# A transformer layer on eight cores: attention's closing barrier out, scatter paced by the shared stage, down weights split by inner dimension

## The edit

The barrier goes: each engine waits for just what it needs. The loads of Wo's first inputs (`atn`, and the residual rows `xb`) are issued within attention. Each scatter waits for a unit of the shared stage (unit 7 + n for tile n). The down weights are laid out so that part 4 holds the first half of the inner dimension for all 2048 columns and part 5 the second; before, part 4 held columns 0 to 1023. Part 4 is then read by the four `down(b, q, 0)` alone and freed behind them. The shared down weights are cast to bfloat16 in DRAM during attention and loaded from there at the tail (2 x 2 MB read in place of 2 x 4 MB). The residual rows of the tail have six buffers in place of four, and two are loaded during the experts.

```diff
@@ buffers @@
+    swdb = spill("swdb", [2 * 128, 8192], BF16)
...
-    x1b = [nc.alloc_sbuf_tensor_at(f"x1b{i}", [128, 2048], F32,
-                                   offset=(WO3 + 2 * 16384 if i < 2 else hT_OFF) + (i % 2) * 8192)
-           for i in range(4)]
+    x1b = [nc.alloc_sbuf_tensor_at(f"x1b{i}", [128, 2048], F32, offset=o) for i, o in enumerate(
+        (P3_OFF + 57344, TOP64 + 49152, WO3 + 32768, WO3 + 40960, hT_OFF, hT_OFF + 8192))]
...
-        def end_phase(e, k):
-            e.drain().then_inc(phase_end, 1)
-            e.wait_ge(phase_end, 5 * k)
@@ tensor_program @@
-            end_phase(pe, 1)
...
+            pe.wait_ge(ve_cp, 2 * NU)
             att_transpose(0, 0)
             att_transpose(0, 1)
...
             def down(b, q, hf):
-                if hf == 0 and q % 2 == 0:
-                    pe.wait_ge(d_w[4 + q // 2], 16 * (b + 1))
+                if q == 0:
+                    pe.wait_ge(d_w[4 + hf], 16 * (b + 1))
                 if hf == 0 and b:
                     pe.wait_ge(ac_bd, 4 * (b - 1) + q + 1)
                 for i in range(4 * hf, 4 * hf + 4):
                     mm = pe.matmul(DB[q][:], acb[b % 2][:, i * 128:(i + 1) * 128],
-                                   wsl[4 + q // 2][:, i * 1024 + (q % 2) * 512: i * 1024 + (q % 2) * 512 + 512],
+                                   wsl[4 + hf][:, i % 4 * 2048 + q * 512: i % 4 * 2048 + (q + 1) * 512],
                                    start=(i == 0), stop=(i == NFC - 1))
                 if hf == 1:
                     mm.then_inc(pe_bd, 1)
+                elif q == 3:
+                    mm.then_inc(pe_bh, 1)
...
                     for i in range(NFC):
                         pe.matmul(tail_bank(n, q),
                                   act_sh[:, i * 2048 + n * 128: i * 2048 + (n + 1) * 128],
-                                  wsl[q // 2][:, i * 1024 + (q % 2) * 512: i * 1024 + (q % 2) * 512 + 512],
+                                  wsl[i // 4][:, i % 4 * 2048 + q * 512: i % 4 * 2048 + (q + 1) * 512],
                                   start=(i == 0), stop=False)
@@ scalar_program @@
-            end_phase(ac, 1)
...
+            ac.wait_ge(d_cs, 64)
             load_shared(0)
             load_shared(1)
+            for i in range(3):
+                ac.wait_ge(d_at[i], 16 * ((NU - i + 2) // 3))
+            for i in range(4):
+                ac.wait_ge(d_z[i], 16 * ((NB - i + 3) // 4))
             evict_att(0, 0)
             evict_att(0, 1)
@@ sync_program @@
             for u in range(NU):
                 if u:
                     store_att(u - 1)
+                if u == 56:
+                    sp.wait_ge(pe_av, 48 * NCH)
+                    sp.dma_start(out=rwb[:], in_=rw.partition_broadcast(128)).then_inc(d_rwb, 16)
+                    for n in range(3):
+                        load_xb(n)
...
             store_att(NU - 1)
-            for i in range(3):
-                sp.wait_ge(d_at[i], 16 * ((NU - i + 2) // 3))
-            end_phase(sp, 1)
...
-            sp.dma_start(out=rwb[:], in_=rw.partition_broadcast(128)).then_inc(d_rwb, 16)
-            load_xb(0)
-            load_xb(1)
-            load_xb(2)
...
             load_block(2)
             load_block(3)
+            load_x1(0)
+            load_x1(1)
             for b in range(NB):
...
             sp.wait_ge(pe_bu, 2 * NB)
-            for n in range(4):
-                sp.dma_start(out=x1b[n][:], in_=x1_sp[n * 128:(n + 1) * 128, :]).then_inc(d_x1b[n], 16)
+            for n in range(2, 6):
+                load_x1(n)
...
@@ gpsimd_program @@
+                elif u <= 24:
+                    i = u // 4 - 5
+                    po.dma_start(out=swdb[i * 128:(i + 1) * 128, :].rearrange("p (a x) -> p a x", x=2048),
+                                 in_=swd[i * 128:(i + 1) * 128, :].rearrange("p (a x) -> p a x", x=2048)
+                                 ).then_inc(d_cd, 16)
...
+            po.wait_ge(d_at[1], 16 * 20)
+            po.wait_ge(d_at[2], 16 * 20)
+            for n in range(NMY):
+                if n % 4 == 0:
+                    u = NU - 4 + n // 4
+                    po.wait_ge(d_at[u % 3], 16 * (u // 3 + 1))
+                if n >= 2:
+                    po.wait_ge(pe_at, 2 * (n - 2) + 2)
+                po.dma_start(out=atn[n % 2][:], in_=at_sp[n * 128:(n + 1) * 128, :]).then_inc(d_atn[n % 2], 16)
+
             for i in range(4):
                 po.wait_ge(d_z[i], 16 * ((NB - i + 3) // 4))
             po.wait_ge(d_cs, 64)
             for i in range(2):
                 po.wait_ge(d_cv[i], 16 * 24)
-            end_phase(po, 1)
-
-            for n in range(NMY):
-                if n >= 2:
-                    po.wait_ge(pe_at, 2 * (n - 2) + 2)
-                po.dma_start(out=atn[n % 2][:], in_=at_sp[n * 128:(n + 1) * 128, :]).then_inc(d_atn[n % 2], 16)
-
             po.wait_ge(ve_rt, 29)
             for n in range(NMY):
+                po.wait_ge(pe_u, 7 + n)
                 po.wait_ge(d_hsc[n % 4], 16 * (n // 4 + 1))
...
                     if k < 4:
                         po.wait_ge(pe_bg if k % 2 == 0 else pe_bu, 2 * (b - 1) + k // 2 + 1)
+                    elif k == 4:
+                        po.wait_ge(pe_bh, b)
                     else:
-                        po.wait_ge(pe_bd, 4 * (b - 1) + 2 * (k - 3))
+                        po.wait_ge(pe_bd, 4 * b)
...
+            po.wait_ge(d_cd, 32)
             for k in range(2):
                 load_part(NB, k)
                 po.dma_start(out=wsl[k][:].rearrange("p (a x) -> p a x", x=2048),
-                             in_=swd[k * 128:(k + 1) * 128, :].rearrange("p (a x) -> p a x", x=2048)
+                             in_=swdb[k * 128:(k + 1) * 128, :].rearrange("p (a x) -> p a x", x=2048)
                              ).then_inc(d_sd, 16)
@@ host @@
     def down_rows(w):
-        return np.asarray(w, dtype=np.float32).reshape(NFC, 128, 2, 1024).transpose(2, 1, 0, 3).reshape(2, 128, 8192)
+        return np.asarray(w, dtype=np.float32).reshape(2, 4, 128, 2048).transpose(0, 2, 1, 3).reshape(2, 128, 8192)
```

More of the change, by code:

```diff
@@ L215, in build_nc @@
             for i in range(4)]
-    al = mkalloc("p5", start=TOP64 + 32768 + 16384)
+    al = mkalloc("p5", start=TOP64 + 57344, limit=TOP64 + 60416)
     dg = [al(f"dg{i}", (128, 128), BF16) for i in range(4)]
@@ L254, in sem @@
             return stack.enter_context(nc.semaphore(name))
-        phase_end = sem("phase_end")
         d_id = sem("d_id"); ve_init = sem("ve_init")
@@ L273, in build_nc @@
         d_wo = sem("d_wo"); d_rt = sem("d_rt"); po_z = sem("po_z")
-        d_cs = sem("d_cs")
+        d_cs = sem("d_cs"); d_cd = sem("d_cd")
         d_cv = [sem(f"d_cv{i}") for i in range(2)]
@@ L293, in build_nc @@
         pe_bg = sem("pe_bg"); pe_bu = sem("pe_bu"); ac_bs = sem("ac_bs"); ve_ba = sem("ve_ba")
-        pe_ba = sem("pe_ba"); ac_ba = sem("ac_ba")
+        pe_bh = sem("pe_bh"); pe_ba = sem("pe_ba"); ac_ba = sem("ac_ba")
         pe_bd = sem("pe_bd"); ac_bd = sem("ac_bd")
@@ L299, in build_nc @@
         d_eb = [sem(f"d_eb{i}") for i in range(4)]
-        d_x1b = [sem(f"d_x1b{i}") for i in range(4)]
-        d_out = [sem(f"d_out{i}") for i in range(4)]
+        d_x1b = [sem(f"d_x1b{i}") for i in range(6)]
+        d_out = [sem(f"d_out{i}") for i in range(6)]
         pe_z = sem("pe_z"); ve_z = sem("ve_z"); ve_bn5 = sem("ve_bn5"); ve_mv5 = sem("ve_mv5")
         ac_s5 = sem("ac_s5"); ve_s5 = sem("ve_s5"); ac_o = sem("ac_o"); ve_dg = sem("ve_dg")
-        def end_phase(e, k):
-            e.drain().then_inc(phase_end, 1)
-            e.wait_ge(phase_end, 5 * k)
         def tensor_program(pe):
@@ L699, in scalar_program @@
                 ac.wait_ge(ve_s5, n + 1)
-                ac.activation(x1b[n % 4][:], x1b[n % 4][:], AF.Identity, bias=s[:, 5:6],
+                ac.activation(x1b[n % 6][:], x1b[n % 6][:], AF.Identity, bias=s[:, 5:6],
                               scale=s[:, 1:2]).then_inc(ac_o, 1)
@@ L748, in vector_program @@
                                      rcp[u % 2][:, s:s + 1], None, ALU.mult).then_inc(ve_att, 1)
-            end_phase(ve, 1)
             def shared_mult(u):
@@ L901, in vector_program @@
             for n in range(NMY):
-                x, s, v, bs = x1b[n % 4], sc5[n % 2], mv5[n % 2], bst5[n % 2]
-                ve.wait_ge(d_x1b[n % 4], 16 * (n // 4 + 1))
+                x, s, v, bs = x1b[n % 6], sc5[n % 2], mv5[n % 2], bst5[n % 2]
+                ve.wait_ge(d_x1b[n % 6], 16 * (n // 6 + 1))
                 for q in range(4):
@@ L986, in store_att, with load_xb @@
                              in_=att_t[u % 3][:].rearrange("p (s x) -> p s x", x=128)).then_inc(d_at[u % 3], 16)
+            def load_xb(n):
+                if n >= 3:
+                    sp.wait_ge(d_x1s[n % 3], 16 * (n // 3))
+                    sp.wait_ge(ve_h, n - 2)
+                sp.dma_start(out=xb[n % 3][:], in_=xmine[n * 128:(n + 1) * 128, :]).then_inc(d_xb[n % 3], 16)
```

(26 more changed lines are left out.)

## The computation

```python
q, k, v = x @ Wq, x @ Wk, x @ Wv                    # rope on q and k
attn = softmax(q @ k.T / sqrt(128))                 # 16 heads, S = 8192
x = layernorm(x + (attn @ v) @ Wo)
h = rmsnorm(x)
probs = softmax(h @ router_w); topv, topi = top_k(probs, 2); topv /= sum(topv)
moe = sum over the 2 experts e: topv_e * ((silu(h @ w_gate[e]) * (h @ w_up[e])) @ w_down[e])
sh = (silu(h @ sw_gate) * (h @ sw_up)) @ sw_down
x = layernorm(x + moe + sh)                         # D = 2048, F = SF = 1024
```

## The kernel as it stood

| | |
|---|---|
| time, median of 3 runs | 4308.82 us (4301.21 to 4313.58) |
| profiled execution, its own time | 4306.65 us |
| span of its slowest core | 4305.1 us (cores 4257.0 to 4305.1) |
| PE busy in the span | 4040.6 us (94%) |
| ACT, DVE, POOL busy | 2474.0, 753.0, 363.1 us |
| granted TensorE clock, mean | 0.986 |
| from 2720 to 2752 us | PE busy 26.66 of 32 us, granted clock 0.80 |
| from 3259 to 4060 us (experts) | PE busy 754.95 of 801 us, granted clock 0.98 |
| from 4120 to 4180 us (end of the experts, start of the tail) | PE busy 40.06 of 60 us, granted clock 0.83 |
| from 4180 to 4305 us (tail) | PE busy 108.52 of 125 us, granted clock 0.95 |

### Its profile

One profiled execution on the slowest core, in us unless ns is written; L12 is line 12 of the kernel. 1 busy time (PEld: TensorE's weight loads), 2 busy tenths in 40 slices (PEclk: granted clock), 3 DMA queues, 4 the chain that ended last, 5 costly groups with the idle time before them and its releaser, 6 DMA issues.

```text
span 4305.1 us, 76737 instructions; the slowest of 8 cores (4257.0 to 4305.1 us)
## 1 busy us (share of the span) xinstructions
PE 4040.6 (94%) x30520; PEld 2336.4 (54%) x31066; DVE 753.0 (17%) x1595; ACT 2474.0 (57%) x2036; POOL 363.1 (8%) x426
## 2 busy tenths in 40 slices
PE   5999999999999999999999999798999999999988
PEld 2444445666666666666666666444444444444433
DVE  1433664000000000000000000244100000000025
ACT  2332003999999999999999999343101211221212
POOL 0000000000000000000000000000202222222221
PEclk9999999999999999999999999899999999999999
DMA  8995215954564343534342333444655466455178
GB/s 211 251 262 176 83 55 153 141 93 83 104 123 79 69 84 64 120 68 84 64 84 44 65 64 65 158 176 163 207 159 176 130 206 198 166 163 167 40 210 308
DMA packets 245321, 571.97 MB, mean 133 GB/s; under 512 B 154224, under 2 KB 183024, under 8 KB 217712
## 3 DMA queue, kind: packets, MB, share of 16 engines
q0 software_dynamic: 65744, 297.43, 30.3%
q1 hardware_dynamic: 167712, 194.10, 14.5%
q10 hardware_dynamic: 11520, 75.50, 5.6%
HBM read 937.32 MB, written 242.48 MB: 274 GB/s over the span
## 4 chain that ended last, share of the span: by engine, by line
PE 87%; DMA 6%; issue 4%; ACT 2%; DVE 1%; POOL 0%; another core or an unknown queue 0%; ACTq 0%; DVEq 0%; POOLq 0%; SPq 0%
PE pS L362 22%; PE pS L371 22%; PE pS L326 10%; PE pS L502 10%; PE pS L519 6%; PE pS L322 5%; DMA wsl<-wsp,widx 4%; PE pS L417 3%; PE pS L451 3%; PE pS L460 3%; PE pS L551 2%; DMA p_wv<-wv 1%; ACT hT L623 1%; DVE p_bst L767 0%; DVE p_xb L764 0%
## 5 line engine op out<-in xcount | busy, mean ns | idle before, releaser
L607 ACT ACTIVATE p_expS<-pS,cexpb 128x1536 bf16<-128x1536 f32 x1366 | 1962.4, 1591 | 79.0 <-PE pS L362 74.5
L371 PEld LDWEIGHTS pS<-vtb,p_expS 128*128 128x128 bf16 x8192 | 522.9, 98 | 177.8 <-issue 20.6
L371 PEld LDWEIGHTS pS<-p_vtb,p_expS 128*128 128x128 bf16 x8192 | 520.3, 97 | 170.2 <-issue 12.2
L371 PE MATMUL pS<-vtb,p_expS 128*128 128x129 bf16 x8192 | 584.4, 220 | 8.4 <-issue 7.7
L371 PE MATMUL pS<-p_vtb,p_expS 128*128 128x129 bf16 x8192 | 581.0, 220 | 2.6 <-issue 2.0
L502 PE MATMUL pS<-wsl,hbk 128*128 128x512 bf16 x2457 | 554.9, 381 | 13.5 <-DMA wsl<-wsp,widx 10.2
L362 PE MATMUL pS<-qtb,ktb 128*128 128x512 bf16 x1877 | 517.7, 379 | 34.6 <-issue 27.9
L362 PE MATMUL pS<-qtb,p_ktb 128*128 128x512 bf16 x1878 | 515.0, 377 | 29.2 <-issue 26.0
L502 PEld LDWEIGHTS pS<-wsl,hbk 128*128 128x128 bf16 x2496 | 243.4, 98 | 302.2 <-issue 20.9
L738 DVE COPY p_avc<-pS 128x264 f32<-128x264 f32 x64 | 27.7, 433 | 1850.5 <-PE pS L371 1850.5
L519 PE MATMUL pS<-wsl,acb 128*128 128x512 bf16 x1209 | 283.6, 388 | 39.6 <-DMA wsl<-wsp,widx 37.9
(11 more groups left out here) (123 smaller groups left out, 2293.9 us busy)
## 6 DMA issues: line engine op xcount, KB each, us to landing
wsp<-wall POOLq DMA_DIRECT2D x48, 2048.0 KB, 15.9
p_xs<-xT ACTq DMA_DIRECT2D x64, 1024.0 KB, 11.4
hs_sp<-p_zt POOLq DMA_DIRECT2D x39, 512.0 KB, 5.3
eo_sp<-eo SPq DMA_DIRECT2D x39, 512.0 KB, 2.7
p_xb<-xmine SPq DMA_DIRECT2D x16, 1024.0 KB, 6.3
x_sp<-p_xb SPq DMA_DIRECT2D x16, 1024.0 KB, 3.8
x1b<-x_sp SPq DMA_DIRECT2D x16, 1024.0 KB
out<-x1b SPq DMA_DIRECT2D x16, 1024.0 KB, 10.4
```

What stands on the lines that cost most here:

```text
L371: return pe.matmul(av_acc(s), expS[c // 3 % 3][:, c % 3 * 512 + s * 128: c % 3 * 512 + (s + 1) * 128], vtb[u // 16 % 2][:, k * VW: k * VW ...
L607: ac.activation(expS[G % 3][:, 0:w], pS[:, G % 2 * 1536: G % 2 * 1536 + w], AF.Exp, bias=cexpb[:], scale=float(HD ** -0.5)).then_inc(ac_ex ...
```

## Measured

The kernel now needs 1.0% less time.

The changed kernel took 4265.25 us in the median, and the ratio to the kernel before is 0.9895, 95% interval 0.9878 to 0.9912: about 45 us of 4309, faster. The forecast was 4268 us. In some runs the cores of one die ran at a lower granted clock and took some per cent longer; they are left out of the ratio and of all that follows.

The account below looks back on a forecast made before the run. The prediction took TensorE, busy in 94% of the span, to bound the kernel, leaving only gaps at three seams. Savings of 17 + 13 + 10 = 40 us gave 4268 us, range 4248 to 4288.

Parts of the forecast that it names:

- The experts: Change of expert: eight matmuls go ahead of the wait for the last down part, 1.8 us per expert, 13 us in all.
- the last part's landing: Change of expert: the last down part still lands when it did, its buffer free no sooner and the queue's bytes the same.
- The end of attention: Last attention matmul to first product with Wo: about 15 us from the gap plus 2 us of clock, together 17 us.
- 8 us for what stays: End of attention: the last store, three groups of transposes and two evictions remain in the gap, some 8 us.
- 2 us of clock: Wo's first 31 matmuls, 0.29 us each against 0.22 at full clock: a shorter gap should save 2 us.
- The tail: After the experts: first tile done during store and gather, half the shared weights' load bytes gone; 10 us off.
- The scatter's pace: Scatter paced by the shared stage, ending about 75 us before the experts start; given no gain.
- The other side: Late scatter and loads delay the first expert block 30 us or more, tail gives back its 10: about 4325 us; slower 0.03.

## Looking back

### Why the prediction was right, and where its terms were off

**The outcome.** The change took about 45 us (ratio 0.9895, interval 0.9878 to 0.9912) where 40 were forecast, and its main cause is that TensorE now reads the second down part eight matmuls later at each change of expert. That alone is worth 24 us: with only this wait moved back to its old place, the expert stage took 878.5 us against 854.9, mean of eight cores, and 882.4 before the change. The mean of the cores' spans rose by 21 us with it, from 4240.4 us (10 executions, none above 4247.3) to 4261.6 (6, none under 4253.5). The rest lies in two seams, 12.2 us at the end of attention and 10.8 in the tail, less 4.4 us lost in attention.

**The experts: right step, term half the size.** The forecast counted eight matmuls of 0.22 us for eight experts and wrote 13 us; the product is 14. The waits for down weights did fall by about that: from 34.3 to 17.5 us on the mean core, and from 32.5 to 17.5 with the one wait alone, 15 us. The step that failed was to take a wait for its own length. After a long wait the clock is lower for a while: before the change, TensorE waited 4.78 us for the second part on core 6 and then needed 7.59 us for 23 matmuls that take 5.13 at the next block, with a granted clock of 0.76 from 3345.3 to 3359.7 us, wait and matmuls together, so in part at 1.2 GHz. The rows of TensorE in the kernel before, and that window:

```profile
3352.17 7.59 PE L519 MATMUL pS<-wsl,acb 128*128 128x512 bf16 x23 [4.78 <-DMA wsl<-wsp,widx]
3375.80 5.13 PE L519 MATMUL pS<-wsl,acb 128*128 128x512 bf16 x23
3345.30:3359.70 14.40, 9.62 (x36) 4.04 (x38) 0.00 (x0) 2.34 (x4) 0.91 (x1) 0.76 0.80 201
```

What the stage took beyond its work and its waits for weights fell from 15.8 to 6.7 us, and that is the clock: half of TensorE's busy time at 1.2 GHz in the stage was 13.1 us before and 3.7 after. All waits for weights fell by 18.4 us together, so each microsecond of waiting taken away brought some half a microsecond more. The Trainium skill, page "TensorE: Matmul & The Clock Gate", section "HAM oscillation — how this bites in real kernels", describes work behind a wait for a DMA starting cold; by that rule, the trace agrees: with the wait at its old place the granted clock was 0.76 over the matmuls behind a wait of 3.17 us, and in the changed kernel it was 1.00 over those behind one of 1.03 us. The profile of the kernel before had the wait and the slow matmuls, and the forecast used only the wait.

**Why the release is worth nothing.** The change also lets the first down part's load start earlier, by eight matmuls, an estimated 1.7 us at 0.22 each. With that alone undone the expert stage took 849.4 us, no more than the 849 to 857 us of kernels that have it. The forecast had said that the last part's landing would set the end, since its buffer comes free no sooner; the run agrees.

**The end of attention: right step, term too large.** 17 us were forecast and 12.2 measured: the gap from the last attention product to the first product with Wo fell from 21.8 to 9.6 us, and came back to 21.4 with the barrier of five engines and the loads behind it put back. Three sizes were off. The forecast took the gap of the slowest core, 23.7 us, which is 2 us above the mean. It left 8 us for what stays, where 9.6 were measured. And it counted on 2 us of clock: the granted clock still fell to 0.80 from 2708 to 2718 us, as TensorE had little to do while ScalarE waited for the last store, and the first 32 products with Wo took 8.56 us where the next took 6.92.

**A cost that the forecast left out.** Attention itself became 4.4 us longer, 1983.0 against 1978.6 us. Nearly all of it lies in two of its 64 units: unit 20, counted from 0, took 34.6 us in place of 31.2, and the last one 31.0 in place of 30.1. Unit 20 is where the new cast of the shared down weights is issued, and every kernel with that cast showed 33.5 us or more there. The forecast gave the work added in attention no time at all. In the traces the loss is idle time in which TensorE waited for nothing in the program: such gaps of over 1 us add up to 8.4 us of attention on the mean core before and 12.1 after, 2.2 of that in unit 20 and 0.8 in the last unit, and neither unit had one before.

With the barrier and the loads behind it put back alone these gaps were 7.8 us, none of them in the last unit, and attention took 1978.2 us. So what the removed barrier brought in its own stretch, 11.8 us, stands against a longer attention: the two kernels with the barrier took 1978.2 and 1978.6 us for it, the six without took 1981.7 to 1986.9. In the last unit, where the loads moved ahead are under way, that has a reason in the code; for the units before, no run shows one. Over the whole span the removed barrier brought 1.7 us between those two profiles: 11.8, less 4.8 in attention and less 5.7 in the experts, where it is spread. Between the means over all executions it brought 4.8 us (4245.2 over two, 4240.4 over ten, which themselves go from 4233.3 to 4247.3). That the kernel as a whole gains the 12 us of the stretch is not shown.

**The tail: right.** 10 us were forecast; 8.3 and 2.5 were measured, in the stretch up to the first diagonal product and in the one behind it; the 2.5 were no term of the forecast, and do not come from the float32 weights. With the float32 weights read again in the tail, the first stretch went from 19.2 to 26.9 us, and TensorE waited 13.2 us for them on one core. Their transfer had also held up the last block's store: it took 13.47 us before, 2.95 after, and 12.76 with the float32 weights read again. The gather's transfer didn't gain: 12.71 and 12.50 us.

**The scatter's pace: right, nothing.** The shared stage took 227.8 us before and 227.7 after. Without the pace it took 229.3 in one profile, 237.0 on one core; that is too little to say that the pace guards against something.

**The other side.** The late scatter was named as the danger: it would hold up the first expert block. Its last transfer was issued about 70 us before the experts began, and the waits for weights in the first block were 4.2 us before and 2.9 after on the mean core.

**The sum.** 12.2 + 27.5 + 8.3 + 2.5, less 4.4 in attention and 0.2 in the two middle stretches, is 45.9 us. That the forecast of 40 came so near is in part luck: the experts' term was 14 us too small, the attention's 5 too large, and 4 us of cost in attention were missed.

### What to carry to other kernels

When a weight is loaded in parts, cut it along the dimension that lets the first part feed all the work that can be done without the second: moving one wait behind eight matmuls, with the same bytes at the same time, was worth 24 us. Price a wait of TensorE's with what follows it: look at the duration of the matmuls behind it, not at the wait alone. And where cores are independent, settle a stage by its mean over the cores; the slowest core of two runs can be two different cores.

### What the runs showed of the hardware that was not expected

TensorE can stand still while it waits for nothing in the program. In attention of the changed kernel, on core 2, at unit 20:

```profile
1373.00 1.44 PE L357 MATMUL pS<-qtb,p_ktb 128*128 128x512 bf16 x3 [3.66 <-issue]
```

On core 5 the idle time there was 4.49 us. At that time the cast of the shared down weights, three stores of zeros and the next queries were all in the queues. In the kernel before, no core has such a gap of over 0.3 us from 1340 to 1410 us, but it has them elsewhere, and full DMA engines are not needed for one. This is its core 4, where only 17 packets, 0.02 MB, started from 1274.3 to 1278.4 us:

```profile
1278.43 1.37 PE L371 MATMUL pS<-p_vtb,p_expS 128*128 128x129 bf16 x11 [4.23 <-issue]
```

The profile lists instructions as a DMA queue of their own. This is its line for the gap on core 2 above, from 1369.4 to 1373.0 us (packets, MB, share):

```profile
q8 instruction: 1, 0.02, 1.8%
```

In the attention of all eight profiles 271 such gaps are over 1 us long, and every one ends 0.6 to 1.9 us after a packet of 16 KB of this queue has landed, though such packets come some 11 us apart in attention. For the gap on core 2 it came 22.0 us after the one before. So late instructions fit all of them; no run varied this, and what makes the packet late stays open. The Trainium skill, page "Runtime: NRT & Kernel Launch", section "Instruction fetch mechanics", says that each sequencer fetches its next block of instructions through a DMA queue of its own and that the cost is mostly hidden. The traces agree on the queue; if late instructions are the cause, the cost was not hidden here.

With the scatter unpaced, gaps of 2.13 and 2.66 us stood in the shared stage, at a DMA share of 1.02. They look alike and are not: between 3046.4 and 3084.7 us no packet of that queue is on the trace of this core. Their cause is open.

Cores with the same code and nearly the same work differ. In the changed kernel the expert stage took 830.6 us on core 6, close to the 825 of work alone, and 864.8 on core 2. The transfers that ended last at the changes of expert took 16.0 to 18.6 us on core 6 and 17.1 to 25.6 on core 2. Which cores do well differs somewhat from run to run. The runs don't show why.
